# Post-norm decoder layer with a top-2 mixture of experts: last routing round and block table moved into the attention part, row loads moved to the sync engine

## The diff under test

The last round of routing becomes a fourth router of the attention part: its VectorE work comes in the last step of that part, its counts on TensorE and its exponentials on ScalarE too. The block table is computed on VectorE after it, the padding DMAs are issued on the sync engine, and the last four indirect DMAs on GpSimd, all ahead of the join. The matrices of experts 0 and 1 are loaded in the last step of the attention part, into the place where the staging buffers of the matrices lay. A matrix load is now two DMAs of 1 MB. In the experts part the sync engine issues all row loads: the first eight in a row (six buffers of their own for blocks 0 to 5, and the two old ones), mixed with the loads of the other matrices, the rest two blocks ahead in a loop of its own. ScalarE issues none.

```diff
+def block_table(dve, chain, sem, rt, cmp):
...
+    dve.tensor_copy(rt["endi"][:, :], ends).then_inc(sem("table"), 1)
...
@@ attention
-    router = [Router(rt, n, sem, BK[1][:, 0:2 * P], BK[1][:, 2 * P:4 * P]) for n in range(3)]
-    ROUTE_EXPS = {(9, 1): 0, (B, 0): 1, (B + 1, 1): 2}
-    ROUTE_COUNTS = {(9, 6): (0, "V", 10), (B, 3): (1, "Oc", B - 2), (B + 1, 3): (2, "Oc", B - 1)}
+    router = [Router(rt, n, sem, BK[1][:, 0:2 * P], BK[1][:, 2 * P:4 * P]) for n in range(4)]
+    ROUTE_EXPS = {(9, 1): 0, (B, 0): 1, (B + 1, 1): 2, (B + 1, 7): 3}
+    ROUTE_COUNTS = {(9, 6): (0, "V", 10), (B, 3): (1, "Oc", B - 2), (B + 1, 3): (2, "Oc", B - 1),
+                    (B + 1, 7): (3, "R", B - 1)}
...
+        def first_experts():
+
+            for k in range(2):
+                sp.wait_ge(sem(f"wr_w{k}"), 16 * NE)
+            for e in range(2):
+                if e:
+                    sp.wait_ge(sem("ld_W"), 32 * e)
+                for k in range(2):
+                    sp.dma_start(W[:, e, k].rearrange("p c n -> p (c n)"), dW[e, :, k].rearrange("p c n -> p (c n)")
+                                 ).then_inc(sem("ld_W"), 16)
...
+            if isinstance(i, int) and i == B + 1:
+                first_experts()
             if on(i - 2):
                 wait(sp, "x2", i - 1)
...
+        sp.wait_ge(sem("table"), 1)
+        for e in range(NE):
+            end = sp.value_load(rt["endi"][0:1, e:e + 1], min_val=0, max_val=NE * STRIDE)
+            sp.dma_start(XS[bass.ds(end, P), :], fill[:, :]).then_inc(sem("wr_fill"), 16)
         sp.wait_ge(sem("wr_x2"), 32 * B)
-        sp.wait_ge(sem("wr_fill"), 32)
-        for k in range(2):
-            sp.wait_ge(sem(f"wr_w{k}"), 16 * NE)
...
         iterations(step, dve, chain, 8 * 3 + 8)
+        block_table(dve, chain, sem, rt, cmp[:, :, :])
...
+        send_rows(pool, sem, rt, XS, 3, 0, 4)
@@ experts
+    def rows_of(j, n):
+        return XH[j] if isinstance(j, int) and j < HEAD else XB[n % 2]
...
+        def load_rows(j, n):
+            at = sp.value_load(RBi[0:1, bass.ds(j, 1)], min_val=0, max_val=NE * ROOM)
+            sp.dma_start(rows_of(j, n)[:, :], XS.rearrange("(j p) c -> j p c", p=P)[bass.ds(at, 1)]
+                         .rearrange("j p c -> p (j c)")).then_inc(sem("ld_XB"), 16)
+
+        load_weights(2)
+        sp.wait_ge(sem("wr_fill"), 32 + 16 * NE)
+        sp.wait_ge(sem("table"), 2)
+        sp.wait_ge(sem("scatter"), 16 * 2 * NT)
+        for j in range(HEAD + 2):
+            wait(sp, "ld_XB", 16 * j)
+            load_rows(j, j)
+            if j % 2 and j // 2 + 3 < NE:
+                load_weights(j // 2 + 3)
+        load_weights(NE - 1)
+
+        def step(j, n):
+            if isinstance(j, int) and (j < HEAD or j + 2 >= NBLK):
+                return
+            wait(sp, "XT", j + 1)
+            wait(sp, "wv", j + 1)
+            wait(sp, "tok", j + 1)
+            wait(sp, "ld_XB", 16 * (j + 2))
+            load_rows(j + 2, n)
+
+        blocks(step, sp)
...
@@ experts, ScalarE
-        def more_rows(j, n):
-            wait(act, "wv", j + 1)
-            wait(act, "tok", j + 1)
-            wait(act, "ld_XB", 16 * (j + 2))
-            load_rows(j + 2, n % 2)
...
-            if not (fixed and j + 2 >= NBLK):
-                more_rows(j, n)
```

More of the change, by code:

```diff
@@ L38 @@
 TMAX = max(z - a for a, z in ROUTES)
+ROUND, HEAD, LAG = 6, 6, 3
+ROUNDS = (NBLK - HEAD - 2) // ROUND
 STRIDE = T + P
@@ L114, in build @@
         rt[f"keep{n}"] = sb(f"keep{n}", [P, NE, n + 1])
+    rt.update(endi=sb("endi", [P, NE], I32), RBf=sb("RBf", [P, NBLK + 1]), RBi=sb("RBi", [P, NBLK + 1], I32),
+              BEf=sb("BEf", [P, NBLK + 1]), BEi=sb("BEi", [P, NBLK + 1], I32), PKf=sb("PKf", [P, ROUNDS]),
+              PKi=sb("PKi", [P, ROUNDS], I32), cnt=sb("cnt", [P, 4, NE]), cnti=sb("cnti", [P, 2, NE], I32))
     outer = dict(ident=ident, identb=identb, mhalf=mhalf, LG=LG, X2R=X2R, SC=SC, b1c=b1c, dW=dW, XS=XS, YS=YS,
                  fill=fill, rt=rt)
+    outer["W"] = nc.alloc_sbuf_tensor_at("W", [P, NE, 2, 2, WC], F16, offset=nc.sbuf_base)
     with ExitStack() as inner:
@@ L206, in place, with of_rounds @@
                         ).then_inc(self.sem("posu"), 1)
+def block_table(dve, chain, sem, rt, cmp):
+    desc, jrow, ones, BEf, PKf, RBf, cnti = (rt[k] for k in ("desc", "jrow", "ones", "BEf", "PKf", "RBf", "cnti"))
+    a, z = ROUTES[-1]
+    ends = rt[f"cum{z - a}"][:, :, z - a]
+    n127, nb, cb, steps = (rt["cnt"][:, k, :] for k in range(4))
+    shape = [P, NBLK + 1, NE]
+    dve.tensor_copy(rt["endi"][:, :], ends).then_inc(sem("table"), 1)
+    chain(dve.tensor_scalar(n127, desc[:, :], float(STRIDE), float(P - 1 - NE * STRIDE), ALU.mult, ALU.add))
+    chain(dve.tensor_tensor(n127, n127, ends, ALU.add))
+    chain(dve.tensor_copy(cnti[:, 0, :], n127))
+    chain(dve.tensor_scalar(cnti[:, 1, :], cnti[:, 0, :], 7, None, ALU.arith_shift_right))
+    chain(dve.tensor_copy(nb, cnti[:, 1, :]))
+    chain(dve.tensor_tensor_scan(cb, ones[:, 0:NE], nb, 0.0, ALU.mult, ALU.add))
+    chain(dve.tensor_scalar(steps, nb, -1.0, float(ROOM), ALU.mult, ALU.add))
+    chain(dve.tensor_tensor(cmp, jrow[:, :].unsqueeze(2).to_broadcast(shape),
+                            cb.unsqueeze(1).to_broadcast(shape), ALU.is_ge))
+    chain(dve.tensor_reduce(BEf[:, :], cmp, AX.X, ALU.add))
+    chain(dve.tensor_tensor(cmp, cmp, steps.unsqueeze(1).to_broadcast(shape), ALU.mult))
+    chain(dve.tensor_reduce(RBf[:, :], cmp, AX.X, ALU.add))
+    chain(dve.tensor_tensor(RBf[:, :], RBf[:, :], jrow[:, :], ALU.add))
+    chain(dve.tensor_scalar(RBf[:, :], RBf[:, :], float(NE * ROOM), None, ALU.min))
+    dve.tensor_copy(rt["RBi"][:, :], RBf[:, :]).then_inc(sem("table"), 1)
+    chain(dve.tensor_scalar(BEf[:, :], BEf[:, :], float(NE - 1), None, ALU.min))
+    def of_rounds(r):
+        first = HEAD - 2 + r
+        return BEf[:, first:first + ROUND * (ROUNDS - 1) + 1:ROUND]
+    for r in range(ROUND, -1, -1):
+        chain(dve.scalar_tensor_tensor(PKf[:, :], of_rounds(r + 1) if r == ROUND else PKf[:, :],
+                                       float(NE), of_rounds(r), ALU.mult, ALU.add))
+    chain(dve.tensor_copy(rt["PKi"][:, :], PKf[:, :]))
+    dve.tensor_copy(rt["BEi"][:, :], BEf[:, :]).then_inc(sem("table"), 1)
 def send_rows(pool, sem, rt, XS, r, first, count):
@@ L228, in ps @@
         return ctx.enter_context(nc.psum_tensor(name, shape, dt))
+    W = outer["W"]
+    wst = [sb(f"wst{k}", [P, WC]) for k in range(2)]
+    w16 = [sb(f"w16_{k}", [P, 2, WC], F16) for k in range(2)]
     wq, wk, wv, wo = (sb(n, [P, KT, D]) for n in ("wq", "wk", "wv", "wo"))
@@ L271, in attention @@
     gate = sb("gate", [P, KT, NE])
-    wst = [sb(f"wst{k}", [P, WC]) for k in range(2)]
-    w16 = [sb(f"w16_{k}", [P, 2, WC], F16) for k in range(2)]
     wmx = sb("wmx", [P, 2, NG, NE])
@@ L278, in attention @@
     b1t = sb("b1t", [P, NE, FT])
+    cmp = sb("cmp", [P, NBLK + 1, NE])
     SA = ps("SA", [P, 2, 512])
@@ L417, in later_loads @@
             sp.dma_start(fill[:, :], ap["fill"]).then_inc(sem("ld_fill"), 16)
-            for name in ("ids", "tri", "desc", "jrow"):
-                sp.dma_start(rt[name][:, :], ap[name]).then_inc(sem("ld_route"), 16)
             sp.dma_start(b1t[:, :, :], ap["b1t"]).then_inc(sem("ld_b1"), 16)
@@ L460, in fill_rows @@
         def fill_rows(i):
+            if isinstance(i, int) and i == 1:
+                for name in ("ids", "tri", "desc", "jrow"):
+                    sp.dma_start(rt[name][:, :], ap[name]).then_inc(sem("ld_route"), 16)
             if not isinstance(i, int) or i != 0:
@@ L953, in routes @@
                     router[2].place(dve, chain)
+                elif u == 7:
+                    router[3].centre(dve, chain)
+                    router[3].shares(dve, chain)
+                    router[3].choose(dve, chain, 0)
+                    router[3].choose(dve, chain, 1)
+                    router[3].join(dve, chain)
+                    router[3].place(dve, chain)
         def step(i, mode):
@@ L1103, in _, with route_constants @@
         pool.memset(minus[:, 0:QT], -1.0).then_inc(sem("minus"), 1)
[L1104 to L1107, removed]
         pool.wait_ge(sem("ones"), 3)
         pool.wait_ge(sem("minus"), 2)
-        pool.wait_ge(sem("ones_r"), 3)
-        for n in widths:
-            pool.memset(rt[f"keep{n}"][:, :, 0:1], 0.0).then_inc(sem("ones_r"), 1)
+        def route_constants():
+            widths = [n for n in range(TMAX + 1) if f"keep{n}" in rt]
+            pool.memset(rt["ones"][:, :], 1.0).then_inc(sem("ones_r"), 1)
+            for n in widths:
+                pool.memset(rt[f"keep{n}"][:, :, :], 1.0).then_inc(sem("ones_r"), 1)
+            pool.wait_ge(sem("ones_r"), 3)
+            for n in widths:
+                pool.memset(rt[f"keep{n}"][:, :, 0:1], 0.0).then_inc(sem("ones_r"), 1)
+            pool.wait_ge(sem("ld_route"), 64)
+            pool.tensor_copy(X2R[:, :, D + 2], rt["ids"][:, :]).then_inc(sem("ones_r"), 1)
```

(36 more changed lines are left out.)

## What the kernel has to compute

```python
# x: (16, 256, 256); 16 heads of 16; 8 experts, hidden width 1024, top 2
x = _layernorm(x + attention(x))                  # self-attention with a per-head linear position bias
x = _layernorm(x + cross_attention(x, ctx_1024))  # 120 context rows, masked
# mixture of experts, on the 4096 rows of x
logits = x_flat @ gate_w.T
probs = jax.nn.softmax(logits / TEMPERATURE, axis=-1)
topk_probs, topk_idx = jax.lax.top_k(probs, 2)
hidden = jax.nn.relu(jnp.einsum('th,ehf->tef', x_flat, w1) + b1[None])
all_out = jnp.einsum('tef,efh->teh', hidden, w2) + b2[None]
gathered = jnp.take_along_axis(all_out, topk_idx[:, :, None], axis=1)
y_flat = jnp.sum(gathered * topk_probs[:, :, None], axis=1)
x = _layernorm(x + y)
```

## Baseline

| | before |
|---|---|
| median of 3 runs | 1405.01 us (1401.64 to 1410.19) |
| profiled execution: its own time, its span | 1412.4 us, 1410.5 us |
| busy in the span: PE, DVE, ACT, POOL | 1101.7 (78%), 1033.9 (73%), 574.9 (41%), 490.1 us (35%) |
| last gate logits copied (`LG`, VectorE) | starts at 823.91 us |
| first row block: load issued, first transpose | 853.91 us, 859.7 us |
| last row block: first transpose | 1354.1 us |
| VectorE idle before `hlo`, 142 times | 113.8 us, ended by ACT `hhi` |
| TensorE in 860 to 910 us and in 910 to 960 us | busy 32.88 and 43.94 us, granted clock 0.88 and 0.97 |
| row loads (`XB<-d_rows`), issue to landing | 1.9 / 2.1 / 7.7 us (min, median, max) |

### One profiled run, no edit

One profiled execution on the slowest core, in us unless ns is written; L12 is line 12 of the kernel. 1 busy time (PEld: TensorE's weight loads), 2 busy tenths in 40 slices (PEclk: granted clock), 3 DMA queues, 4 the chain that ended last, 5 costly groups with the idle time before them and its releaser, 6 DMA issues. The chain is left out here.

```text
span 1410.5 us, 32810 instructions
## 1 busy us (share of the span) xinstructions
PE 1101.7 (78%) x9894; PEld 780.2 (55%) x9895; DVE 1033.9 (73%) x2469; ACT 574.9 (41%) x1026; POOL 490.1 (35%) x603
## 2 busy tenths in 40 slices
PE   3679898898888888888887523788888888888870
PEld 2456666665655555655555313566666666666650
DVE  2669999999978888999887732566666666666664
ACT  1345555555545556665655201222222232222224
POOL 1233434434243254455525650122222222222224
PEclk8889999999999999999998656999999999999995
DMA  8567786686747767997775547622222222222227
GB/s 205 115 157 167 178 186 143 164 185 163 149 94 175 211 137 221 247 250 186 188 225 181 177 179 267 217 39 38 37 37 37 37 37 37 38 38 40 41 30 246
DMA packets 152516, 194.00 MB, mean 138 GB/s; under 512 B 30508, under 2 KB 133820, under 8 KB 149195
## 3 DMA queue, kind: packets, MB, share of 16 engines
q1 hardware_dynamic: 127768, 165.21, 44.7%
q0 software_dynamic: 13296, 17.83, 7.5%
q10 hardware_dynamic: 11376, 9.98, 2.7%
HBM read 122.63 MB, written 66.16 MB: 134 GB/s over the span
## 5 line engine op out<-in xcount | busy, mean ns | idle before, releaser
L1320 PE MATMUL HB<-xhi,W 128*128 128x128 f16 x2272 | 294.9, 223 | 63.3 <-DVE xlo L1484 58.9
L1320 PEld LDWEIGHTS HB<-xhi,W 128*128 x2272 | 204.0, 99 | 106.6 <-issue 88.9
L1584 POOL DMA_INDIRECT d_sums<-ysc,tok x71 | 111.0, 1563 | 371.3 <-ACT ysc L1399 340.4
L1320 PE MATMUL HB<-xlo,W 128*128 128x128 f16 x1136 | 227.5, 222 | 0.0
L1049 ACT ACTIVATE PT<-SB 128x1024 f32<-128x1024 f32 x128 | 131.1, 1024 | 142.9 <-PE SB L677 141.0
L777 DVE TENSOR_REDUCE mneg<-SA 128x4 f32<-128x1024 f32 x128 | 156.6, 1223 | 44.3 <-PE SA L629 42.3
L1499 DVE SCALAR_TENSOR_TENSOR hlo<-HB,hhi 128x512 f16<-128x512 f32 x142 | 98.2, 692 | 113.8 <-ACT hhi L1391 113.8
L1391 ACT ACTIVATE hhi<-HB 128x512 f16<-128x512 f32 x142 | 84.8, 597 | 159.2 <-DVE HB L1491 105.8
L1320 PEld LDWEIGHTS HB<-xlo,W 128*128 x1136 | 113.2, 100 | 51.1 <-issue 2.2
L1399 ACT ACTIVATE ysc<-yb,wv 128x256 f32<-128x256 f32 x71 | 36.1, 508 | 192.7 <-DVE yb L1523 190.0
L1491 DVE SCALAR_TENSOR_TENSOR HB<-HB,SC,b1c 128x512 f32<-128x512 f32 x142 | 106.7, 751 | 9.1 <-PE HB L1320 5.5
(11 more groups left out here) (211 smaller groups left out, 2447.2 us busy)
## 6 DMA issues: line engine op xcount, KB each, us to landing
wst<-in_w SPq DMA_DIRECT2D x32, 1024.0 KB, 10.2
d_w<-w SPq DMA_DIRECT2D x16, 1024.0 KB, 8.3
W<-d_w SPq DMA_DIRECT2D x8, 2048.0 KB, 8.2
k_stack<-d_k SPq DMA_DIRECT2D x96, 128.0 KB
XB<-d_rows ACTq DMA_DIRECT2D x71, 130.0 KB, 2.1
d_q<-q_part SPq DMA_DIRECT2D x16, 384.0 KB, 6.0
d_k<-k_part SPq DMA_DIRECT2D x16, 384.0 KB, 2.7
q_stack<-d_q SPq DMA_DIRECT2D x16, 384.0 KB, 4.7
```

The lines of the kernel that those rows point to most:

```text
L1320: mm = pe.matmul(out, w.rearrange("p e n -> p (e n)"), x[n % 2][:, k, :], start=(k == 0 and half == 0 and x is xhi), stop=(k == KT - 1 and ...
L1584: pool.indirect_dma_start(YS, bass.IndirectOffsetOnAxis(ap=tok[n % 6][:, 0:1], axis=0), ysc[n % 2][:, :], None, compute_op=ALU.add).then_i ...
```

## Forecast, written ahead of the run

The prediction took a ring of VectorE and ScalarE to set the pace where the change acts. Gains of 39 us (loop), 8 us (first steps) and 7 us (join) sum to 54 us: 1405 - 54 = 1351 us, range 1328 to 1376 us.

## On the chip

The edit saved 4.8% of the run time.

| | before | after |
|---|---|---|
| median | 1407.8 us (1401.64 to 1412.75, 10 runs) | 1340.56 us (1334.48 to 1346.98, 10 runs) |
| ratio to before | | 0.9522, 95% interval 0.9496 to 0.9548 |
| span of the profiled execution | 1410.5 us | 1338.2 us |

The account below looks back on a forecast made before the run.

Parts of the forecast that it names:

- The main cause: Loop: ScalarE's row load between `xhi` and `hhi` delays `hhi` by 0.76 us; without it `hlo` starts about 0.67 us earlier.
- The term of the loop: Some 63 blocks, `hlo` about 0.67 us earlier in each: 42 us, of which 39 us were counted.
- the ring: VectorE and ScalarE waiting for each other in each loop step, claimed to set the pace where the change acts.
- TensorE's own work: Estimated at about 5.4 to 5.6 us per step against a mean step of 6.95 us, so it allows the gain.
- The term of the first steps: First six steps, 860 to 909 us: eight buffers take most of the row-load waits off the path; 8 us counted.
- The stall at block 8: Sync engine waits for expert 6's matrices before loading block 8's rows, giving a stall; no separate size given.
- The term of the join: Round, table and padding, about 15 us of work, run before the join; 7 us gain counted.
- the join's own 10 us: At the join: 10 us claimed to stay exposed behind the round, table and padding moved ahead of it.
- The way to the other side: Lower clock or TensorE's wait cancels the ring's gain, matrix loads delay the join some 10 us: 1408 us; within 1%: 0.05.
- A lower clock: In the loop, TensorE packed more densely is granted a lower clock; one possible reason for 1408 us, no own chance.
- Its wait for `xlo`: TensorE's wait after `xlo` holds the loop step, so the ring gains nothing; one possible reason for 1408 us.

## Review

### Why the prediction was right

It foretold 1351 us (1328 to 1376) and gave 0.93 to faster by over 1%; the kernel takes 1340.6 us against 1407.8 us. The direction and the main cause were right. The sum of its terms, 54 us, was 13 us short of the medians' 67 us, and the terms of the first steps and of the join were explained wrongly.

**The main cause is the place of the row loads in ScalarE's program, and it was forecast.** In the loop VectorE and ScalarE wait for each other in turn. ScalarE used to read the next row number and issue the row load between `xhi` and `hhi`, so that `hhi` started 0.76 us after `xhi` had ended, and VectorE stood before `hlo` meanwhile. Without the load a step takes 6.23 us instead of 6.94 us; over 63 steps this is 44.7 us of the 72.3 us between the traces. Three runs show it. With the loads from block 8 on put back on ScalarE alone, the changed kernel took 1383.7 us and 6.96 us a step. With those loads alone given to the sync engine, the kernel before took 1363.9 us and 6.21 us a step. And with the load merely moved behind the first `hhi`, still on ScalarE, it took 1359.1 us and 6.22 us a step.

**The term of the loop was a little small.** From one step it was read as 0.67 us, times 63, cut from 42 to 39 us without a reason from the trace. Measured were 0.71 us a step and 44.7 us. That these two figures lie so close is in part luck, because something else now sets the step. `hlo` starts 0.49 us after `xlo` instead of 1.35 us, so in the steps shown the ring gave back 0.86 us; but the chain of waits in the loop now runs through TensorE alone (27% of the whole span, against 1% before), and its busy share rose from 86.5% to 95.7%. TensorE's own work was put at 5.4 to 5.6 us a step; by its busy share it is 6.0 us, before (86.5% of 6.94 us) and after (95.7% of 6.23 us). It left room, but 0.4 to 0.6 us less than was thought. In the loop every kernel without the load between `xhi` and `hhi` took 6.21 to 6.24 us a step, apart from the 6.34 us of the one with two buffers, whose stretch holds a stall at block 8.

**The term of the first steps was mis-sized and its cause was wrong.** The prediction gave 8 us, for eight buffers. Blocks 0 to 7 became 16.8 us shorter, and none of that is due to the buffers: with two buffers the same stretch took 42.0 us, against 42.1 us. Most of it hangs on the order on the sync engine's queue: before, the matrix loads ran one after the other on one engine while ScalarE's row loads competed with them and took 5.67 to 7.66 us each to land; after, further matrices are asked for only behind every second row load. With a matrix load behind each of the first five rows the stretch went back from 42.1 to 53.9 us and the kernel to 1354.6 us. So in the changed kernel this order is worth 11.8 us, against 16.8 us gained. The other 5.0 us no run separates. They are near 7 x 0.71 us, the loop's own gain, but that is not shown to be their cause: with the load moved behind the first `hhi` in the kernel before, where these blocks still waited for their rows, the stretch fell by 1.2 us only.

**The stall at block 8 was foreseen, and the eight buffers were not seen to be what hides it.** The prediction had the sync engine wait for expert 6's matrices before it loads block 8's rows. In the changed kernel TensorE waited 0.4 us there; with two buffers it waited 6.1 us. The median is 1343.3 us then, 2.7 us more, which the intervals of the ratios do not separate.

**The term of the join was right in size (7 us; 8.5 us measured) by two errors that cancelled.** It said that the join's own 10 us would stay exposed behind the moved work. About half of them did: in every trace the experts part issued its first DMA 5.2 to 5.5 us after GpSimd's last indirect DMA of the attention part had ended (829.4 and 834.6 us before, 833.7 and 839.2 us after), and the sync engine's padding, issued until 838.1 us, fell into that time. The last round started 0.28 us after the logits instead of 10.82 us, and the first row load was issued 10.2 us earlier. On the other side the load of block 0 was taken to need "some 5 us" as before; it needed 7.71 us, since it was issued right behind 3 MB of biases and matrices. With round, table and padding put back behind the join, it was issued 29.7 us after the logits instead of 19.8 us, but landed in 2.07 us, and the kernel took 1344.7 us. So the moved work gave 10 us and the order of the loads took over 5 us back. The 4.3 us left are what the traces show; the ratio's interval (0.951 to 0.959) overlaps that of the changed kernel. The other 4.2 us of the 8.5 us stayed with the work put back: the load of block 0 landed in 2.07 us there and in 5.67 us in the kernel before.

**The way to the other side did not come.** A lower clock was feared when TensorE is packed more densely: the granted clock in the loop was 0.99 before and 1.00 after, the level of 2.4 GHz. Its wait for `xlo` was feared to hold the step: that wait, 55.5 us in 909 to 1350 us before, does not appear among the waits of the loop after.

The Trainium skill, "DMA: Bandwidth & Descriptors", section "Issuing engines are not separate DMA queues", says that starting DMAs from several engines saves only the sequencer's time for the issue, "which is usually small relative to the DMA itself". The traces agree with the first half: the issue and the reading of the row number were all there was to save. They show what the second half leaves out: 0.76 us are small beside the 2.1 us to landing, and still cost 45 us, because they stood in a ring of two engines, 63 times.

What stays open: what the early matrices of experts 0 and 1 are worth by themselves was not tried; they may hold part of the 5.0 us of the first blocks and of the 4.2 us of the join that no run takes apart.

### What to carry to other kernels

Look at where in its program an engine issues a DMA: between two operations for which another engine waits, it lengthened every step here (by 0.71 us, where the stop was 0.76 us), and one operation later, in a wait that the engine had anyway, it cost nothing that the step showed. Try that move first: here it alone took the kernel from 1408.1 to 1359.1 us, with no buffer, no other queue and no other engine. When small urgent loads and large patient ones share the DMA engines, decide how many small ones go per large one; in the changed kernel that ratio, not the number of buffers, set the pace of the first blocks. And look at what will hold the step once the wait is gone: here TensorE took over at 6.2 us a step, and by the chain of waits the ring is no longer what holds the loop.

### What the runs showed of the hardware that was not expected

- A row load of 130 KB landed in 2.07 us with no matrices under way, and in 7.71 us when it was issued behind 3 MB on the same queue.
- The experts part began a nearly fixed time after GpSimd's last work. In the four traces with the last round behind the join, it issued its first DMA 5.20 to 5.21 us after the end of GpSimd's last indirect DMA; in the four with the round ahead of it, 5.53 to 5.54 us after. In the first four GpSimd was the last engine at work. In the other four the sync engine still issued padding until about 1.1 us before that DMA (838.14 and 839.24 us in the kernel after), and which of the two held the join there the traces do not tell. Half of the 10.8 us between the logits and the last round in the kernel before was GpSimd still at its indirect DMAs (until 829.4 us), half this delay. What the delay is made of was not tried.
- The same attention part ended at quite different times: its last copy of the logits started at 813.95, 817.59 and 823.91 us in three traces in which nothing of it was changed, while the stretch from there to block 0 was 36.8 us in all three. Stretches between marks told effects of 1 us apart where whole times scatter by 10 us.
